# Turning eight adjacency tiles of a graph layer on VectorE instead of TensorE

### What is the reference?

```python
deg = adj.sum(axis=1)
dis = (deg + 1e-08) ** (-0.5)
a_norm = dis[:, None] * adj * dis[None, :]
h = a_norm @ x
x = layernorm(x + (h @ W.T + b))
```

### What was edited?

The tiles 5, 7, ..., 19 of layer 0 are flipped by VectorE and moved by DMAs as in the attention layers. The flip of tile t+2 stands first in VectorE's row t, and its move first in SyncE's row t (for tile 5: late in VectorE's row 3). Those tiles are requested one tile earlier; the even tiles are requested after `store_turned` and before `keep`. The arriving turned `x` of layer 1 goes to two slots in `qT` instead of five in `blocks`, and the halves of the split weights are written in `w16` instead of `columns`. The factor of the split is `ascale` in layer 0.

```diff
+FLIPPED_FIRST = tuple(range(5, TILES - 1, 2))
...
-            return X_RING // 2 if l == 1 else X_RING
+            return 2 if l == 1 else X_RING
...
+            if l == 1:
+                return qT[:, r, :, :, :].rearrange("p h k n -> p (h k n)").bitcast(F32)
...
-        unit_halves = columns_flat[:, 0:KD * D].bitcast(F16).rearrange("p (h n) -> p h n", h=2)
-        first_halves = w16[:, :, :, :].rearrange("p h k n -> p h (k n)")
+        unit_halves = w16[:, :, :, :].rearrange("p h k n -> p h (k n)")
...
             def keep(t, s):
 
-                sp.wait_ge(group_lo, groups_of(0, t))
+                if t in FLIPPED_FIRST:
+                    for h in range(2):
+                        sp.wait_ge(half_lo[h], inner(0, t) + 1)
+                else:
+                    sp.wait_ge(group_lo, groups_of(0, t))
...
-                    if l == 0 and t < 2:
+                    if l == 0 and not last:
...
+                    ahead_free = l == 0 and t % 2 == 0 and t + 1 in FLIPPED_FIRST
                     if l == 0:
+                        if t + 2 in FLIPPED_FIRST:
+                            move(0, t + 2, s)
+                        if ahead_free and t + 3 < TILES:
+                            load(0, t + 3, 1 - s)
                         if t % 3 == 1 and 3 < t <= 3 * UNITS + 1:
                             unit_store(t // 3 - 1)
                         if t % 3 == 1 and 3 < t < 3 * UNITS:
...
                             store_turned(0, t - 1, 1 - s)
-                        if not is_tail(t) and not first:
+                        if t + 2 in FLIPPED_FIRST:
+                            load(0, t + 3, 1 - s)
                             keep(t + 1, 1 - s)
+                        elif not is_tail(t) and not first:
+                            keep(t + 1, 1 - s)
+                            if t + 3 < TILES and not ahead_free:
+                                load(0, t + 3, 1 - s)
...
-                    if is_attention[l] and not is_end(t):
+                    if is_attention[l] and not is_end(t) or l == 0 and t in FLIPPED_FIRST:
                         for h in range(2):
                             pe.wait_ge(half_lo[h], inner(l, t) + 1)
...
-                            if not is_tail(t):
+                            if not is_tail(t) and t + 1 not in FLIPPED_FIRST:
                                 turn_group(t + 1, 1 - s, g)
-                            pe.wait_ge(group_lo, CHUNKS * t + g + 1)
+                            if t not in FLIPPED_FIRST:
+                                pe.wait_ge(group_lo, nth_group(0, t, g) + 1)
...
-                    if l == 0 and not is_tail(t):
+                    if l == 0 and t + 1 in FLIPPED_FIRST:
+                        split_hi_of(t + 1, 1 - s)
+                    elif l == 0 and not is_tail(t):
                         copy_tail(t + 1, 1 - s)
...
                     for g in range(CHUNKS):
-                        if l == 0 and not is_tail(t):
+                        if l == 0 and t + 2 in FLIPPED_FIRST and g == (0 if t in FLIPPED_FIRST else 4):
+                            flip(0, t + 2, s)
+                        if l == 0 and t + 1 in FLIPPED_FIRST:
+                            if g in (0, 2):
+                                split_lo_of(t + 1, 1 - s, (g // 2,))
+                        elif l == 0 and not is_tail(t):
                             lo_of_group(t + 1, 1 - s, g)
```

More of the change, by code:

```diff
@@ L283, in group_bank @@
         def group_bank(l, t, s, g):
-            return turn_bank[(nth_group(l, t, g) if l == 0 and isinstance(t, int) and t < 2 else s * CHUNKS + g) % 4]
+            return turn_bank[(nth_group(0, t, g) if l == 0 else s * CHUNKS + g) % 4]
         w_in = {i: sem(f"w_in{i}") for i in (WK1, WQ2, WK2, WV2, W0, WQ1)}
@@ L392, in graph_layers, with inner_before, turned_before @@
         INNER = TILES - 2
+        FLIPS = len(FLIPPED_FIRST)
+        def inner_before(l):
+            return FLIPS + (l - 1) * INNER
         def inner(l, t):
-            return (l - 1) * INNER + t - 1
+            return FLIPPED_FIRST.index(t) if l == 0 else inner_before(l) + t - 1
+        def turned_before(t):
+            return len([i for i in range(t) if i not in FLIPPED_FIRST])
         def ends_before(l, t):
-            return TILES * min(l, 1) + 2 * max(l - 1, 0) + (t if l == 0 else t // (TILES - 1))
+            return turned_before(t) if l == 0 else turned_before(TILES) + 2 * (l - 1) + t // (TILES - 1)
         PAIR = [(0, 0), (0, 1), (0, 2), (1, 0), (0, 3), (1, 1), (0, 4), (1, 2), (0, 5), (1, 3), (1, 4), (1, 5)]
@@ L499, in load @@
                     else:
-                        sp.wait_ge(flipped, (l - 1) * INNER)
-                elif l == 0 or isinstance(t, int) and t == 2:
+                        sp.wait_ge(flipped, inner_before(l))
+                elif l == 0 and t - 2 not in FLIPPED_FIRST or isinstance(t, int) and t == 2:
                     sp.wait_ge(group_turned, groups_of(l, t - 2))
@@ L539, in fetch_turned @@
                     for h in range(2):
-                        sp.wait_ge((moved if t < X_RING // 2 else half_lo)[h], (l - 1) * INNER * (MOVED if t < X_RING // 2 else 1))
+                        sp.wait_ge((moved if t < X_RING // 2 else half_lo)[h], inner_before(l) * (MOVED if t < X_RING // 2 else 1))
                 sp.dma_start(x_arrival_slot(l, t), xt_dram[l - 1, t]).then_inc(x_back[t % x_ring(l)], 16)
             def keep(t, s):
-                sp.wait_ge(group_lo, groups_of(0, t))
+                if t in FLIPPED_FIRST:
[3 more added lines that the diff above has]
+                    sp.wait_ge(group_lo, groups_of(0, t))
                 if not isinstance(t, int):
@@ L777, in project @@
                             if l == 1:
-                                pe.wait_ge(group_lo, CHUNKS * TILES)
+                                pe.wait_ge(group_lo, CHUNKS * ends_before(1, 0))
                             else:
@@ L977, in _ @@
                     act.wait_ge(scales_set, 1)
-                    nc.scalar.activation(first_halves[:, 0, :], slot(W0T), ACT.Copy, scale=early_scale[:, 0:1]).then_inc(split_hi, 1)
+                    nc.scalar.activation(unit_halves[:, 0, :], slot(W0T), ACT.Copy, scale=early_scale[:, 0:1]).then_inc(split_hi, 1)
                 elif o < 3:
@@ L1018, in split_hi_of @@
                         act.wait_ge(kept[1], 16 * TILES // 2)
+                    if l == 0:
+                        act.wait_ge(kept[s], per_slot(0, t, s) - 16)
                     for h in range(2):
                         act.wait_ge(moved[h], (inner(l, t) + 1) * MOVED)
-                        nc.scalar.activation(half_of_pT(s, h), columns[:, 2 * h:2 * h + 2, :, :], ACT.Copy, scale=2.0 ** P_BITS)\
+                        nc.scalar.activation(half_of_pT(s, h), columns[:, 2 * h:2 * h + 2, :, :], ACT.Copy,
+                                             scale=2.0 ** P_BITS if l else ascale[:, 0:1])\
                             .then_inc(half_hi[h], 1)
@@ L1212, in _ @@
             dve.wait_ge(split_hi, 1)
-            nc.vector.scalar_tensor_tensor(first_halves[:, 1, :], slot(W0T), early_scale[:, 0:1], first_halves[:, 0, :],
+            nc.vector.scalar_tensor_tensor(unit_halves[:, 1, :], slot(W0T), early_scale[:, 0:1], unit_halves[:, 0, :],
                                            ALU.mult, ALU.subtract).then_inc(split_lo, 1)
@@ L1270, in flip @@
                 n = inner(l, t)
-                dve.wait_ge(exps_done, (l - 1) * TILES + t + 1)
+                if l:
+                    dve.wait_ge(exps_done, (l - 1) * TILES + t + 1)
+                else:
+                    dve.wait_ge(a_in[s], a_loaded(0, t, s))
                 for h in range(2):
@@ L1334, in split_lo_of @@
                 def split_lo_of(t, s, halves_=(0, 1), l=l):
+                    factor = 2.0 ** P_BITS if l else ascale[:, 0:1]
                     for h in halves_:
@@ L1339, in split_lo_of @@
                             rows_i = slice(i * SQ, (i + 1) * SQ)
-                            nc.vector.scalar_tensor_tensor(pT[:, s, TILES:BLOCKS, rows_i], columns[:, i, 0:TILES - 1, :], 2.0 ** P_BITS,
+                            nc.vector.scalar_tensor_tensor(pT[:, s, TILES:BLOCKS, rows_i], columns[:, i, 0:TILES - 1, :], factor,
                                                            pT[:, s, 0:TILES - 1, rows_i], ALU.mult, ALU.subtract)
@@ L1343, in split_lo_of @@
                         third = pT[64:96, s, TILES - 1, both].rearrange("p (i n) -> p i n", i=2)
-                        nc.vector.scalar_tensor_tensor(third, columns[64:96, 2 * h:2 * h + 2, TILES - 1, :], 2.0 ** P_BITS, third,
+                        nc.vector.scalar_tensor_tensor(third, columns[64:96, 2 * h:2 * h + 2, TILES - 1, :],
+                                                       factor if l else factor[64:96], third,
                                                        ALU.mult, ALU.subtract).then_inc(half_lo[h], 1)
```

### What does the profiler show before the change?

How to read it: one execution, slowest core, us unless ns; L and a number is a source line. 1 busy time by engine, 2 the same in 40 slices (tenths; PEclk the granted TensorE clock), 3 DMA queues, 4 the chain that set the end, 5 groups by cost and what they waited for, 6 DMA issues and landing times.

```text
span 2314.9 us, 33774 instructions
## 1 busy us (share of the span) xinstructions
PE 2263.3 (98%) x12815; PEld 1154.1 (50%) x12815; DVE 1419.9 (61%) x2670; ACT 560.8 (24%) x743; POOL 162.5 (7%) x292
## 2 busy tenths in 40 slices
PE   7989999999999999999999999999999999999997
PEld 4545555545555555554554555555555554444443
DVE  5885666554666766677675566666666667333333
ACT  3872333221222122221233222122221224100000
POOL 0001111110000000000000000000000000011111
PEclk9999999999999999999999999999999999999999
DMA  9747877860344444433453144444433446133342
GB/s 371 286 175 266 292 263 274 295 209 1 103 125 126 125 116 125 123 111 112 120 162 106 36 130 125 126 117 124 124 109 112 119 107 197 42 138 134 134 147 93
DMA packets 121453, 347.16 MB, mean 150 GB/s; under 512 B 22078, under 2 KB 55870, under 8 KB 103202
## 3 DMA queue, kind: packets, MB, share of 16 engines
q1 hardware_dynamic: 107026, 298.03, 40.1%
q0 software_dynamic: 14336, 47.89, 6.1%
HBM read 209.67 MB, written 78.49 MB: 124 GB/s over the span
## 4 chain that ended last, share of the span: by engine, by line
PE 86%; DVE 4%; SPq 3%; issue 3%; ACT 2%; DMA 2%; POOL 0%; DVEq 0%; ACTq 0%; POOLq 0%
PE bank L898 46%; PE bank L815 23%; PE bank L786 8%; PE bank L800 5%; PE bank L836 2%; SPq L520 2%; PE bank L852 1%; ACT junk L958 1%; DMA m<-in_L_gnn_Wv 1%; DVE cmax L1400 1%; PE bank L727 1%; ACT arow L1061 0%; DMA pT<-in_adj 0%; DVE pT L1340 0%; DVE deg L1191 0%
## 5 line engine op out<-in xcount | busy, mean ns | idle before, releaser
L898 PE MATMUL bank<-v,pT 128*128 128x512 f16 x5248 | 1163.3, 380 | 5.7 <-DMA pT<-turned_adjacency 2.7
L898 PEld LDWEIGHTS bank<-v,pT 128*128 128x128 f16 x5248 | 512.2, 98 | 592.8 <-issue 12.6
L815 PE MATMUL bank<-xT,qT 128*128 128x512 f16 (+1 forms) x3168 | 617.4, 354 | 0.5 <-DVE qT L1377 0.5
L815 PEld LDWEIGHTS bank<-xT,qT 128*128 128x128 f16 x3168 | 293.3, 98 | 312.2 <-DVE qT L1377 1.0
L1021 ACT ACTIVATE pT<-columns 128x1408 f16<-128x1408 f32 x80 | 110.2, 1377 | 561.2 <-DMA columns<-blocks 561.2
L786 PE MATMUL bank<-w,xT 128*128 128x512 f16 x1056 | 231.7, 379 | 2.5 <-ACT v L1004 1.7
L1061 ACT ACTIVATE arow<-arow,negmax,const 128x2708 f32<-128x2708 f32 x44 | 116.3, 2643 | 371.9 <-DVE negmax L1418 196.7
L1275 DVE STREAM_TRANSPOSE blocks<-arow 128x2688 f32<-128x2688 f32 x40 | 119.1, 2978 | 120.2 <-ACT arow L1061 120.2
L786 PEld LDWEIGHTS bank<-w,xT 128*128 128x128 f16 x1056 | 102.3, 98 | 128.3 <-issue 8.3
L1400 DVE TENSOR_REDUCE cmax<-arow 128x1 f32<-128x512 f32 (+1 forms) x264 | 158.9, 615 | 2.5
L1353 DVE SCALAR_TENSOR_TENSOR pT<-bank,ascale,pT 128x512 f16<-128x512 f32 x132 | 87.9, 679 | 96.2 <-ACT pT L1043 95.6
(11 more groups left out here) (188 smaller groups left out, 1325.0 us busy)
## 6 DMA issues: line engine op xcount, KB each, us to landing
arow<-in_adj SPq DMA_DIRECT2D x67, 1354.0 KB, 6.4
columns<-blocks SPq DMA_DIRECT2D x640, 88.0 KB, 2.1
turned_adjacency<-pT SPq DMA_DIRECT2D x22, 1376.0 KB, 6.2
pT<-turned_adjacency SPq DMA_DIRECT2D x22, 1376.0 KB, 5.8
x_rows<-xn POOLq DMA_DIRECT2D x66, 256.0 KB, 2.4
x_turned<-xt SPq DMA_DIRECT2D x264, 64.0 KB, 4.6
xr<-x_rows POOLq DMA_DIRECT2D x66, 256.0 KB, 3.1
blocks<-x_turned SPq DMA_DIRECT2D x46, 256.0 KB, 6.4
```

The costliest lines, as they stand in the source:

```text
L815: last = nc.tensor.matmul(b[:, 0:w], qT[:, s, qh, k, :], xT[:, xh, k, 512 * c:512 * c + w], start=(n == 0), stop=(n == 3 * KD - 1))
L898: last = nc.tensor.matmul(out_bank[s][:, :], pT[:, s, ph * TILES + k, :], v16[:, k, vh, :], start=(k == 0 and ph + vh == 0), stop=(k == TI ...
```

### What were the times without the change?

| what | before |
|---|---|
| median of 3 runs (lowest, highest) | 2314.62 us (2313.76, 2315.75) |
| profiled execution, its span | 2316.43 us, 2314.9 us |
| TensorE busy | 2263.3 us (98%) |
| VectorE, ScalarE busy | 1419.9 us (61%), 560.8 us (24%) |
| one row of layer 0, from 251.54 to 267.76 us | 16.22 us, TensorE busy throughout, DMA share 0.78 |
| layer 0 from 284 to 484 us | DMA share 0.79, 275 GB/s, granted clock 1.00 |
| one row of layer 1, from 725.9 to 756.1 us | DMA share 0.43, 121 GB/s |

### Faster or slower?

Slower: a run takes 1.6% more time than it did.

With the change the kernel takes 2350.66 us (2347.11 to 2354.72, 5 runs) against 2315.75 us (2313.76 to 2317.72, 5 runs) measured beside it: a ratio of 1.0155, with a 95% interval of 1.0143 to 1.0167. It is 34.9 us slower, outside the range of the prediction.

What follows compares the result with a forecast made beforehand. It took TensorE to bound layer 0 without waiting: 19.2 us of spared transposes against 10 to 34 us of new waits, likeliest 6 us slower, giving 2321 us, between 2299 and 2336.

Steps and rivals of the forecast that it cites:

- Transposes are spared: TensorE, layer 0: four transposes cost 0.44 us, a tile's groups 2.4 us, so eight tiles save 19.2 us in full.
- Weight loads stand behind flip and moves in rows 7 and 13: Loads land 24 to 30 us into the row, VectorE makes low halves late, TensorE waits 2 to 7 us on each row.
- The start costs 6 to 14 us: Rows 3 to 5: requests queue behind tile 5's moves; VectorE hangs on row 4's weight load, delaying TensorE's fifth group 6 to 14 us.
- Row 10's load adds 0 to 6 us in row 11: Layer 0: the weight load of row 10, behind three tiles, adds a wait of 0 to 6 us in row 11.
- Waits sum to 10 to 34 us: Layer 0: all added waits together, set against 19.2 us spared: between 9 us faster and 15 us slower.
- TensorE never waits: Layer 0 before the change: TensorE has no waits, so what it is spared counts in full.
- The other side: If DMAs drain faster, weight loads land inside the slack, a few microseconds of wait remain at the start; about 2300 us.
- The forecast of slower: Whole kernel: slower by over 0.2%, chance 0.55, likeliest 6 us slower.

### Why was the prediction wrong?

The main cause of the outcome is that the moves hold SyncE, whose program is in order, for 10 to 11 us in every second row of layer 0, and that the requests behind them leave late. Sixteen DMAs of that size, issued at the head of those rows with no tile flipped and nothing in layer 0 that used them, held SyncE for 13 to 15 us and made the kernel 17 us slower (2332.65 us beside 2315.54); the same bytes as a single DMA cost nothing (2315.45 us), and the adjacency tiles landed as fast after their issue in both. In the changed kernel these issues also wait for a flip, and tiles, stores and weight loads stand behind them, so that TensorE stood still for 44.1 us and ran 10.5 us longer at a lower clock, against 19.2 us of spared transposes.

Point by point:

- *Transposes are spared, 2.4 us for a tile and 19.2 us in all.* Right. Where no weights are split, two rows took 30.04 us without a wait, before 32.44.
- *Weight loads stand behind flip and moves in rows 7 and 13, and TensorE waits at rows 9 and 15, 2 to 7 us each.* The mechanism was right, the size wasn't: the waits were 9.5 and 8.7 us. (The terms given, a landing 24 to 30 us into the row, 6 us of work and a need at 30.0 us, make 0 to 6 us and not 2 to 7.) The prediction let the flip start with its row. It started 7.7 us late in row 7, of which it waited 5.4 us for its own adjacency tile, since that had been requested behind the moves of the row pair before. The load left 22.7 us into the row, not 17; VectorE began on it 7.8 us later, and from there to the last low half 8.9 us passed, not 6. With tile 6 requested ahead of tile 5's moves the kernel took 2346.6 us; with VectorE's wait for the weights taken out as well, and the loads writing the same bytes to DRAM that nobody reads, it took 2330.5: 16 us.
- *The start costs 6 to 14 us, because VectorE hangs on the weight load until well into row 5.* Too small, and most of it for another reason. TensorE waited 13.15 us at the head of row 5 and 4.45 us at its fifth group. At the head two things were late: tile 6, requested at 233 us behind tile 5's moves, and the halves of tile 5 itself, ready at 235.5 us where TensorE was done with row 4 at 227.9. With tile 6 requested ahead of the moves the kernel won only 4 us (2346.6 us): 6.9 us of wait for the halves remained at the head, and the fifth group's wait grew to 6.9 us. The prediction had taken tile 5 to be ready in time.
- *Row 10's load adds 0 to 6 us in row 11.* Just above: 6.7 us.
- *Waits sum to 10 to 34 us.* This step failed: 44.1 us were measured. Each wait had been worked out as if the rows before it had run on time, but a late flip makes the next tile's request late, as the request stands behind the moves. With tile 6 already requested early, asking for every next flipped tile ahead of the moves as well took the kernel from 2346.6 to 2332.4 us.
- *Left out: the clock.* Behind each of the five long waits the granted clock was down to between 0.52 and 0.64 for some 5 us, and that cost 10.5 us. The Trainium skill, "TensorE: Matmul & The Clock Gate", section "What's actually happening", says that the low state is the default and that activity lifts it; the 0.52 after a wait of 13 us agrees with this.
- *Also left out:* 4.7 us that the kernel before lost in its own rows 3 and 4, more than half of it in waiting for tile 5, which the changed kernel no longer turns there. So "TensorE never waits" in layer 0 did not hold in full, in the change's favour.
- *The other side: DMAs drain faster, about 2300 us.* They did have room on average: with the moves' bytes added as one DMA for every second row they moved 312 GB/s from 200 to 500 us, against 275 before. In the changed kernel the tiles even landed faster after their issue than before (7.7 us against 9.8 in the median). It didn't help, as the requests themselves were late.

The forecast of slower was right and the one of 6 us wasn't; with the waits at 44 us, the clock at 10 and the 4.7 us taken off, the same sum gives the measured 31 us of layer 0. How the 54.6 us of waits and lower clock divide between the time for which SyncE is held and the lateness that one row hands to the next can't be read off exactly, since the edits overlap. The weight transfers ahead of the moves gave 10.6 us alone, with tile 6 requested early as well 17.6. Even with the weights not waited for and the flipped tiles requested ahead of the moves the kernel was at 2326.1 us, with 11.1 us of wait left at the head of row 5, for the halves of the first flipped tile. Whether moves in fewer, larger pieces would make the change pay wasn't run.

### What carries over to other kernels?

Price the issuing of a transfer as time of the engine that issues it, and list everything that stands behind it in that engine's program with its slack; sixteen small DMAs are not one of sixteen times the size, even if the bytes are the same. The Trainium skill, "DMA: Bandwidth & Descriptors", section "Issuing engines are not separate DMA queues", says that issuing from several engines at once saves only the time it takes to initiate the DMAs, which is usually small beside the DMA itself. Here that time was the cost, 17 us, and the bytes were not; no run here moved the issues to another engine. And when two or more waits on one path are estimated, let the lateness of the first run into the next, and add the time at the lower clock behind each.

### What did the runs show of the hardware?

One issue of an 88 KB move held SyncE for 0.63 us in layer 1 (10.02 us for 16), while the DMA share was below 0.6; at the head of layer 0's rows, right behind a store and a tile of 1.4 MB each, 16 idle ones took 13.0 to 14.9 us, up to 0.93 us each. Moves of tiles that were really flipped show the same: 16 took 10.0 to 11.4 us in the changed kernel (DMA share 0.64 in row 7) and 13.1 us in a stretch with a share of 0.83. So an issue took longer where more was already under way.

A wait of 1.5 us ahead of row 7 was followed by twelve matmuls at full pace (2.59 us, from 282.23 to 284.82), waits of 4.3 us and more by a stretch at the lower clock.
